# First norm in strips of four pairs, transposes and Gram products in two banks, a new order of the work

### Which function is being tuned?

```python
e = stack([tbl_f[ids[:, f]] for f in range(26)], axis=1)      # 512 x 26 x 64
x = layer_norm(dense @ Wd.T, gd, bd)                          # 512 x 128
y = layer_norm(einsum('bnd,ed->bne', e, Ws), gs, bs)          # first norm, over e = 128
y = einsum('bne,pn->bep', y, Wsi)                             # 26 features to 32
y = layer_norm(y, gsi, bsi)                                   # second norm, over p = 32
T = concatenate([x[:, None, :], swapaxes(y, 1, 2)], axis=1)   # 33 rows of 128 a sample
Z = einsum('bnd,bmd->bnm', T, T)[:, TRIL_I, TRIL_J]           # 528 crosses a sample
z = layer_norm(Z @ Wl.T, gl, bl) * (arange(512) < 384)
h = maximum(concatenate([z, dense], axis=1) @ W_top1 + b_top1, 0)
h = maximum(h @ W_top2 + b_top2, 0)
return h @ W_top3
```

### Which lines change?

- In the first three quarters a strip is a whole unit (up to four pairs); the first unit and the last quarter keep strips of two. 21 strips take the place of 32.
- Transposes go to bank pT, Gram products to a bank of their own, pU. The bank pX is gone: its early uses go to pU, pL and pM, and the permuted slots lie in pZ behind the crosses, whose products wait until they have been copied.
- The second norm's product is one operation over both halves of a unit.
- ScalarE moves three lanes instead of two, VectorE one lane, in one copy.
- All three lists are put in a new order, and two loads wait for other strips.

```diff
-STRIPS = [(n, k, min(k + 2, u.pairs[1])) for n, u in enumerate(UNITS) for k in range(*u.pairs, 2)]
+STRIP = 4
+STRIPS = [(n, k, min(k + step, u.pairs[1])) for n, u in enumerate(UNITS)
+          for step in ([STRIP // 2 if n == 0 or u.q == LAST else STRIP]) for k in range(*u.pairs, step)]
...
         pT = bank("pT")
+        pU = bank("pU")
...
-        pX = bank("pX")
...
+        def parts_before(n):
+
+            return UNITS[n].at // SIZE if UNITS[n].q == LAST else 0
...
-            return pX[:, 0:BLOCK * PERM * PG].rearrange("k (b t g) -> k b t g", t=PERM, g=PG)[:, :, lo:hi, :]
+            return pZ[:, 512 - BLOCK * PERM * PG:512].rearrange("k (b t g) -> k b t g", t=PERM, g=PG)[:, :, lo:hi, :]
...
             def stage_t(r):
                 pe.wait_ge(gathered[r], landed(r))
                 after(pe, embT_ready, r)
-                after(pe, prod_ready, r)
...
             def stage_u(r):
                 pe.wait_ge(embT_ready, r + 1)
+                after(pe, prod_ready, r)
...
-                    mm = pe.matmul(pT[:, 2 * P + P * k:2 * P + P * (k + 1)], embT[:, r % 2, P * k:P * (k + 1)],
+                    mm = pe.matmul(pU[:, P * k:P * (k + 1)], embT[:, r % 2, P * k:P * (k + 1)],
...
             def stage_z(n):
                 after(pe, cross_chosen, n)
+                after(pe, pairs_ready, parts_before(n))
...
             def norm2(n):
-                for lo, hi in ((0, u.size), (u.size, w)):
-                    v = dve.tensor_tensor(
-                        tx[:, first + lo:first + hi, 1:1 + PROJ], y2[:, n % 2, lo:hi],
-                        rstd2[:, n % 2, lo:hi, None].broadcast_to([E, hi - lo, PROJ]), ALU.mult)
-                v.then_inc(t_ready, 1)
+                dve.tensor_tensor(tx[:, first:first + w, 1:1 + PROJ], y2[:, n % 2, 0:w],
+                                  rstd2[:, n % 2, 0:w, None].broadcast_to([E, w, PROJ]), ALU.mult).then_inc(t_ready, 1)
...
-            def move_lower_lanes(q, block):
+            def move_lanes(q, block):
-                for lane in range(LANES // 2):
+                for lane in range(LANES - 1):
...
-            def move_upper_lanes(q, block):
+            def move_last_lane(q, block):
                 dve.wait_ge(cross_chosen, FIRST[q + 1])
-                for lane in range(LANES // 2, LANES):
-                    rows, kept = moves(q, block, lane)
-                    v = dve.tensor_copy(rows[:, 0:PAIR_TILES], kept[:, 1:1 + PAIR_TILES])
-                    if lane == LANES - 1:
-                        v = dve.tensor_copy(rows[:, LANE_Q], kept[:, PERM - 1])
-                v.then_inc(moved_dve, 1)
+                rows, kept = moves(q, block, LANES - 1)
+                dve.tensor_copy(rows, kept[:, 1:PERM]).then_inc(moved_dve, 1)
```

More of the change, by code:

```diff
@@ L31 @@
 PAIR_TILES = LANE_Q // 2
+EXTRA, SLOTS = PAIR_TILES, PAIR_TILES + 1
 PERM = PAIR_TILES + 2
@@ L627, in link_part @@
                 pe.wait_ge(pairs_ready, r + 1)
-                for k in (LANE_Q, *range(PAIR_TILES)):
+                for k in (EXTRA, *range(PAIR_TILES)):
                     for j in range(PARTS):
@@ L707, in _ @@
             idle_products(0, 4)
+            transpose_x()
             stage_t(1)
-            transpose_x()
+            idle_products(0, 1)
             stage_u(1)
             sum_x()
+            idle_products(0, 2)
             first_dense(0)
-            idle_products(0, 1)
+            stage_m(0)
+            first_dense(1)
             stage_t(2)
-            first_dense(1)
+            stage_p(0)
+            first_dense(2)
             stage_u(2)
-            stage_m(0)
+            first_dense(3)
+            dense_parts(0)
+            idle_products(1, 2)
             stage_t(3)
-            first_dense(2)
+            stage_m(1)
             stage_u(3)
[L724 to L729, removed]
+            stage_p(1)
             dense_parts(1)
@@ L732, in _ @@
             dense_parts(3)
-            stage_t(5)
-            stage_m(1)
+            stage_z(0)
+            stage_t(4)
+            idle_products(2, 1)
             prepare_link(0, 1)
-            stage_u(5)
-            stage_p(1)
+            stage_u(4)
+            stage_m(2)
             prepare_link(1, 2)
-            stage_t(6)
+            stage_p(2)
             prepare_link(2, 3)
             prepare_link(3, 4)
-            stage_m(2)
+            stage_m(3)
+            stage_t(5)
@@ L745, in _ @@
+            stage_p(3)
+            stage_u(5)
+            stage_z(1)
+            idle_products(4, 2)
+            stage_z(2)
+            idle_products(4, 4)
+            stage_t(6)
+            idle_products(4, 1)
             stage_u(6)
-            stage_z(0)
-            stage_p(2)
+            stage_z(3)
+            stage_m(4)
+            stage_p(4)
+            idle_products(5, 1)
             stage_t(7)
+            idle_products(5, 1)
+            stage_m(5)
             stage_u(7)
-            idle_products(3, 1)
+            link(0, -1, 0)
@@ L753, in _ @@
+            stage_p(5)
+            link(0, 0, 1)
+            link(0, 1, 2)
+            stage_m(6)
             stage_t(8)
-            stage_z(1)
+            stage_z(4)
             stage_u(8)
-            idle_products(3, 1)
+            link(0, 2, 3)
+            stage_p(6)
+            link(0, 3, 4)
+            stage_z(5)
+            stage_m(7)
+            stage_p(7)
             stage_t(9)
-            idle_products(3, 1)
+            transpose_z(0)
             stage_u(9)
-            idle_products(3, 1)
@@ L846, in _ @@
+            stage_p(10)
             stage_z(8)
-            stage_u(23)
-            stage_p(10)
+            stage_t(13)
             transpose_z(1)
+            stage_m(11)
+            stage_u(13)
+            stage_p(11)
             stage_z(9)
[L852 to L855, removed]
+            stage_t(14)
             top1(1, 0, 1)
+            stage_u(14)
             top1(1, 1, 2)
-            stage_t(25)
             top1(1, 2, 3)
-            stage_u(25)
+            top1(1, 3, 4)
@@ L943, in copy_wsT @@
                 act.wait_ge(wsT_made, 1)
-                act.activation(wsT[:, :], pX[:, 0:P], ACT.Copy).then_inc(wsT_ready, 1)
+                act.activation(wsT[:, :], pU[:, 0:P], ACT.Copy).then_inc(wsT_ready, 1)
             def copy_gram():
@@ L950, in copy_gram @@
                     rows = slice(D_SPARSE * half, D_SPARSE * (half + 1))
-                    act.activation(gram[rows, rows], pX[rows, 0:D_SPARSE], ACT.Copy).then_inc(gram_ready, 1)
+                    act.activation(gram[rows, rows], pU[rows, 0:D_SPARSE], ACT.Copy).then_inc(gram_ready, 1)
             def root_x():
@@ L960, in place_sx @@
                 row = slice(SX_ROW, SX_ROW + 1)
-                act.activation(pairsT[row, :, LANE_Q, :], pX[row, :].rearrange("o (q c) -> o q c", q=QUARTERS),
+                act.activation(pairsT[row, :, EXTRA, :], pL[row, :].rearrange("o (q c) -> o q c", q=QUARTERS),
                                ACT.Copy).then_inc(sx_ready, 1)
@@ L1039, in move_lower_lanes @@
                     if lane == 0:
-                        act.activation(rows[:, LANE_Q], kept[:, 0], ACT.Copy)
+                        act.activation(rows[:, EXTRA], kept[:, 0], ACT.Copy)
                 a.then_inc(moved_act, 1)
@@ L1106, in _ @@
             root1(0)
-            place_sx()
             scale1(0)
             root1(1)
+            place_sx()
+            scale1(1)
             copy_dense1(0)
-            scale1(1)
+            copy_m(0)
             copy_embT(2)
             copy_dense1(1)
+            copy_dense1(2)
+            root1(2)
+            scale1(2)
+            square2(0)
             copy_embT(3)
-            copy_m(0)
-            copy_dense1(2)
+            copy_m(1)
+            root2(0)
+            square2(1)
@@ L1120, in _ @@
+            root1(3)
             copy_embT(4)
[L1121 to L1125, removed]
-            scale1(3)
-            copy_embT(5)
[L1129 to L1132, removed]
+            scale1(3)
+            copy_m(2)
+            copy_cross(0)
+            root1(4)
+            scale1(4)
+            root2(1)
+            copy_dense1(3)
+            square2(2)
+            scale_wl(0)
@@ L1133, in _ @@
+            copy_m(3)
+            copy_embT(5)
+            root2(2)
+            scale_wl(1)
+            scale_wl(2)
+            copy_cross(1)
+            square2(3)
+            copy_cross(2)
+            scale_wl(3)
+            root2(3)
             root1(5)
-            square2(1)
             copy_embT(6)
             scale1(5)
-            copy_m(2)
-            scale_wl(0)
-            root2(1)
+            copy_cross(3)
+            move_lanes(0, 0)
+            move_lanes(0, 1)
+            copy_m(4)
@@ L1141, in _ @@
+            move_lanes(0, 2)
             root1(6)
-            scale_wl(1)
+            move_lanes(0, 3)
+            scale1(6)
+            square2(4)
             copy_embT(7)
-            copy_cross(0)
```

(292 more changed lines are left out.)

368 lines of the change are left out of this document (92 added, 276 removed).

### What did one profiled run look like?

How to read it: one execution, slowest core, us unless ns; L and a number is a source line. 1 busy time by engine, 2 the same in 40 slices (tenths; PEclk the granted TensorE clock), 3 DMA queues, 4 the chain that set the end, 5 groups by cost and what they waited for, 6 DMA issues and landing times.

```text
span 176.2 us, 6074 instructions
## 1 busy us (share of the span) xinstructions
PE 152.9 (87%) x2380; PEld 106.1 (60%) x2380; DVE 131.2 (74%) x339; ACT 111.2 (63%) x355; POOL 102.9 (58%) x108
## 2 busy tenths in 40 slices
PE   6995999999887897798988899987969999988663
PEld 3383375855465675546785647665745797867451
DVE  3863428958768898889978999898597889958221
ACT  3120563664977678778867987976486987656330
POOL 2777777777777777777777777777777200000000
PEclk9999799999999999999999999999999999999999
DMA  4646762621111111111111111111111000000000
GB/s 111 181 122 168 237 174 78 212 46 24 35 23 32 24 22 34 24 30 28 33 23 33 23 30 28 24 32 24 26 29 23 19 0 7 4 4 4 4 7 1
DMA packets 8819, 8.72 MB, mean 50 GB/s; under 512 B 4477, under 2 KB 5559, under 8 KB 8791
## 3 DMA queue, kind: packets, MB, share of 16 engines
q0 software_dynamic: 3328, 3.41, 9.8%
q1 hardware_dynamic: 5319, 4.87, 9.4%
q10 hardware_dynamic: 144, 0.05, 0.1%
HBM read 8.33 MB, written 0.00 MB: 47 GB/s over the span
## 4 chain that ended last, share of the span: by engine, by line
PE 62%; ACT 13%; DVE 8%; issue 8%; POOL 4%; DMA 3%; ACTq 0%; DVEq 0%
PE pM L532 8%; PE pZ L559 7%; PE pT L520 7%; PE pL L589 6%; PE pA L544 6%; PE pW L685 4%; POOL emb L395 4%; DVE crossed L1532 3%; PE pW L619 3%; PE pT L511 3%; PE pL L607 2%; ACT embs L993 2%; PE pW L499 2%; DMA emb<-in_tables,rows_sb 2%; PE pL L631 2%
## 5 line engine op out<-in xcount | busy, mean ns | idle before, releaser
L395 POOL DMA_INDIRECT emb<-in_tables,rows_sb x104 | 102.7, 988 | 34.4 <-issue 31.4
L993 ACT ACTIVATE embs<-emb,rstd 128x64 f32<-128x64 f32 x104 | 27.9, 336 | 4.2 <-DVE rstd L1485 4.1
L532 PE MATMUL pM<-mix_sb,embs 128*128 128x192 f32 (+4 forms) x130 | 21.1, 305 | 1.8 <-ACT embs L993 1.8
L1495 DVE SCALAR_TENSOR_TENSOR y<-pA,gs_sb,shift 128x1024 f32<-128x1024 f32 (+1 forms) x17 | 20.9, 1231 | 2.0 <-PE pA L544 1.9
L532 PEld LDWEIGHTS pM<-mix_sb,embs 128*128 128x128 f32 x130 | 19.4, 191 | 4.0 <-ACT embs L993 3.2
L520 PE MATMUL pT<-gram,embT 128*128 128x128 f32 x104 | 19.2, 299 | 2.7 <-ACT embT L974 2.5
L1521 DVE TENSOR_TENSOR tx<-y,rstd 128x512 f32<-128x512 f32 (+1 forms) x34 | 21.0, 659 | 0.1
L544 PE MATMUL pA<-m_sb,ws_sb 64*128 64x512 f32 (+1 forms) x68 | 18.4, 616 | 2.8 <-ACT m_sb L1001 2.8
L974 ACT ACTIVATE embT<-pT 128x256 f32<-128x256 f32 (+1 forms) x32 | 10.9, 342 | 15.5 <-PE pT L511 15.1
L520 PEld LDWEIGHTS pT<-gram,embT 128*128 128x128 f32 x104 | 15.1, 195 | 9.3 <-ACT embT L974 6.9
L1505 DVE TENSOR_REDUCE ss<-sq 128x32 f32<-128x1024 f32 (+1 forms) x17 | 19.5, 1148 | 1.5 <-ACT sq L1007 1.5
(11 more groups left out here) (130 smaller groups left out, 237.0 us busy)
## 6 DMA issues: line engine op xcount, KB each, us to landing
emb<-in_tables,rows_sb POOLq DMA_INDIRECT x104, 2.4
w_sb<-in_w SPq DMA_DIRECT2D x5, 256.0 KB, 3.0
wl_sb<-in_wl SPq DMA_DIRECT2D x4, 256.0 KB, 4.2
dense_sb<-in_dense SPq DMA_DIRECT2D x1, 512.0 KB
w_sb<-in_w SPq DMA_DIRECT2D x1, 512.0 KB
fold_sb<-in_fold SPq DMA_DIRECT2D x1, 256.0 KB
wsi_sb<-in_wsi SPq DMA_DIRECT2D x1, 208.0 KB, 2.5
wd_sb<-in_wd SPq DMA_DIRECT2D x1, 128.0 KB
```

The costliest lines, as they stand in the source:

```text
L395: pool.indirect_dma_start(emb[:, q, pair, D_SPARSE * half:D_SPARSE * (half + 1)], None, tables[:, :], bass.IndirectOffsetOnAxis(rows_sb[:, ...
L532: mm = pe.matmul(pM[:, PROJ * first:PROJ * (first + count)], embs[:, u.q % 2, t, :], mix_sb[:, col:col + count, :].rearrange("p b c -> p ( ...
L993: a = act.activation(embs[:, q % 2, k, cols], emb[:, q, k, cols], ACT.Copy, scale=rstd1[:, r % 2, at:at + 1])
L1495: dve.scalar_tensor_tensor(y2[:, n % 2, 0:2 * u.size].rearrange("e (h b) c -> e h (b c)", h=2), pA[:, :].rearrange("e (h w) -> e h w", h=2 ...
```

### How fast was the old version?

| | us |
|---|---|
| median of 3 runs | 179.43 (178.16 to 180.18) |
| the profiled execution's own time | 178.06 |
| its span in the profile | 176.2 |
| TensorE matmul busy | 152.9 (87%) |
| VectorE busy | 131.2 (74%) |
| ScalarE busy | 111.2 (63%) |
| GpSimd busy | 102.9 (58%) |
| granted TensorE clock, mean | 0.99 |

### What did the forecast say?

The gather was taken to bound the end, so savings before its last landing win only arrears: 2.0 of 2.4 us, plus 0.6 us of tail latency, 179.4 - 2.6 = 176.8 us. Range 173.8 to 180.4 us.

### Faster or slower?

The edit cost 2.2% of the run time.

The changed kernel took 182.36 us (median of 16 runs, 181.48 to 184.01); beside it the kernel before took 179.34 us. The ratio is 1.0216, 95% interval 1.0183 to 1.0249: 3.9 us slower by the ratio. The profiled execution took 182.13 us, with a span of 180.2 us against 176.2 us. The ratios here leave out runs that lay over 1.5% above the fastest of their kernel; the medians do not.

A forecast was written before the change was run, and what follows sets the result against it.

The forecast's parts named there:

- The gather bounds the end; work taken off before it can only win the arrears.: Up to the last landing at 139.9 us: 104 gather issues, unchanged, set the pace; earlier savings win only the 2.4 us.
- arrears: The 2.4 us from the last row's landing at 139.9 us to TensorE turning the last pair; 2.0 us to be won.
- VectorE saves some 12 us.: VectorE's work: 11 strips fewer save some 6 us, joined second norm some 2 us, lane copies some 4 us.
- ScalarE was taken to become lighter.: ScalarE's work: the change was said to take work from VectorE and ScalarE; no size given for ScalarE.
- 0.6 us of the tail's latency.: Behind the gather, in the 33.9 us tail: joined norm, two banks instead of one and new order save 0.6 us.
- The way to a slower kernel: Work behind a strip of four waits up to 5.2 us longer; half still open at the last gather gives 182 us.

### Why was the prediction wrong?

**What made it slower.** The main cause is the order in which the first norm's steps stand in the three engines' lists. With the steps of units 4 to 11 moved by a few places, and strips of four, banks, lanes and joined norm all kept, the ratio to the kernel before fell from 1.0216 (1.0183 to 1.0249) to 1.0081 (1.0044 to 1.0118). That is 2.4 of the 3.9 us. The Trainium skill, "Trainium Architecture — The Big Picture", section "Inside one NeuronCore", says that each engine has its own instruction stream and that engines meet only through semaphores. The trace agrees: in the changed kernel TensorE stood idle for 3.2 us, because the copy of a mix came behind lane copies in ScalarE's list, while transposes further down its own list could have run; with that copy put ahead they started at 63.95 us instead of 67.94 us. That one move by itself only passed the wait on (182.11 us). Between 60 and 140 us TensorE was idle for 12.2 us in the changed kernel, 9.3 us in the kernel before, and 10.9 us with the steps moved and the third quarter in strips of two (180.26 us); it waited 5.7, 2.1 and 3.5 us of that for ScalarE's copies of the mix. That the order costs the time is shown by the runs; which of the places cost how much is not.

**"The gather bounds the end; work taken off before it can only win the arrears."** This step failed. The forecast took the gather as the limit up to its last landing and the 2.4 us from there to TensorE's turning of the last pair as arrears, a debt of which lighter engines pay back 2.0 us. The arrears grew to 4.4 us instead, because the gather was not the limit. By its products' records TensorE waited for rows once in either kernel, from 14.0 us on before the change and from 14.6 us on after it (us in total, times, longest; before, then after):

```profile
PE pT L511 <- DMA emb<-in_tables,rows_sb: 1.9, 1, 1.9
```
```profile
PE pT L517 <- DMA emb<-in_tables,rows_sb: 1.6, 1, 1.6
```

And in the kernel before it was busy for 4.73 of the 4.80 us ahead of the last pair (length, busy us and instructions of TensorE, its weight loads, VectorE, ScalarE and GpSimd, granted clock, DMA share, GB/s), so it was behind with its list, not held by the gather:

```profile
137.50:142.30 4.80, 4.73 (x119) 3.52 (x119) 3.85 (x11) 4.77 (x16) 0.10 (x1) 1.00 0.05 10
```

What sets the distance to the gather is how fast the lists are worked off, and the change wrote new ones: with the steps moved and the third quarter in strips of two the arrears were 1.3 us. The forecast gave the order no price there. Nor does the gather's end decide the kernel's: with the third lane alone put into the kernel before, the last issue came at 136.2 us, 0.3 us earlier than before, and the span was 183.6 us instead of 176.2 us.

**"VectorE saves some 12 us."** By groups of instructions this was about right: 11.4 us. The lane copies went from 8.1 to 3.0 us, somewhat above the 4 us forecast, which stood on rows that do not show them. The joined norm was forecast at 2 us and gave 1.6 us (21.0 to 19.4 us). The strips were forecast at 6 us; product and sum gave 2.8 us (23.7 to 20.9 us) and the reciprocals 1.9 us (6.1 to 4.2 us). The records of neighbours overlap, and the time in which VectorE is busy fell by only 6.8 us (131.2 to 124.4 us). The kernel did not get shorter by it, which fits the chain that ended last in the kernel before: VectorE held 8% of it, TensorE 62%.

**ScalarE was taken to become lighter.** It did not (111.2 to 112.0 us), and the third lane that went there was left out of the sum; ScalarE's lane copies rose from 7.4 to 11.1 us:

```profile
L1038 ACT ACTIVATE pairsT<-crossed 32x128 f32<-32x128 f32 x24 | 7.4, 306 | 1.2 <-DVE crossed L1532 0.9
```
```profile
L1012 ACT ACTIVATE pairsT<-crossed 32x128 f32<-32x128 f32 x36 | 11.1, 307 | 2.8 <-DVE crossed L1459 2.3
```

In the old order this alone cost 3.9%: TensorE idled 2.8 us instead of 1.6 us ahead of the last of the three links, and the granted clock behind it was 0.57, which together account for some 2.7 of the 7 us. In the new order it costs nothing that can be measured: with the lanes put back the kernel took 182.31 us, ratio 1.0204. The forecast named neither.

**"0.6 us of the tail's latency."** The sum took this much off the time behind the last pair, for the joined norm, the two banks and the new order. That time went from 33.9 to 34.3 us, so there was no gain; the granted clock behind 160 us was 0.90 where it had been 1.00, and what the tail would take at the full clock is not shown. The banks alone took 1.0032 times the kernel before (0.9973 to 1.0091), neither better nor worse.

**The way to a slower kernel** was named with 182 us, close to the 182.36 us measured, but that was luck: strips of four were to wait for their eight gathers. They did not wait for gathers. They waited for other engines, and strips of two in the third quarter gave 0.3 points over the moved steps, which is within the intervals.

**What stays open.** About 0.8% remain with the steps moved. Whether that lies in the last quarter's new order, in the five added products of zeros, which were never tried by themselves, or in the banks, whose interval reaches 0.9%, is not settled. The kernel with the steps moved and strips of two in the third quarter, at 178.8 us of span, lost 1.9 us behind the last pair's copy, with a granted clock of 0.91 behind 160 us where the kernel before had 1.00.

### What carries over to other kernels?

Where each engine works through a fixed list, merging steps is a change of the order too: the merged step can stand where the first one stood, too early, or where the last one stood, and the same strips of four took 197.28 us in the old order and 180.28 us in the new one with their steps moved. Ask of busy time saved whether somebody waited for that engine; 6.8 us off VectorE came with no gain. Before a transfer is called the limit, look whether anybody waits for it; TensorE waited for rows once, 1.9 us near the start. Before work is moved from one engine to another, look for where a third one idles behind the engine that receives it.

### What did the runs show of the hardware?

A small increase in TensorE's idle time came with a loss larger than itself. With a third lane of copies given to ScalarE in the kernel before, TensorE idled 2.8 us instead of 1.6 us ahead of a link, the granted clock was 0.57 from 138 to 142 us, and two products of the link took 1.72 and 1.85 us instead of 1.02 us: 1.2 us more of idle time and 1.5 us more of work. The lane was worth 3.7 us of ScalarE and cost 3.9% of the kernel, near 7 us; what made up the other 4 us was not followed.

Less time at the lower clock did not show as a gain. In the changed kernel the stretch at half clock in its middle fell from 6.8 to 3.4 us by one move, TensorE's idle time between 60 and 140 us rose from 12.2 to 13.3 us, and the time stayed at 182.1 us.
